# Gate logits from centred linear parts instead of from the normalised rows

### Which function is being tuned?

```python
def attn(x):                                   # x is layernorm(X)
    q, k, v = x @ Wq.T + bq, x @ Wk.T + bk, x @ Wv.T + bv
    scores = layernorm(q) @ layernorm(k).T / sqrt(128)
    out = sigmoid(scores - log(1024)) @ v
    return (out @ Wo.T + bo) * layerscale

def ffn(x):                                    # x is layernorm(X)
    logits = x @ gate_w.T + expert_bias        # 8 experts
    w, i = top_k(softmax(logits), 2)
    w = w / (sum(w) + 1e-6)
    out = sum over the two chosen experts of w * (gelu(x @ w_up[e].T) @ w_down[e].T)
    return layernorm(out) + x

X = X + layernorm(attn(layernorm(X)))
X = X + layernorm(ffn(layernorm(X)))
```

### What does the change do?

The logits are computed from linear parts. With r1 the reciprocal deviation of the input rows, r2 that of the attention output and r3 that of their sum, the logits are r3 * (x_std * (gate part of x) + r2 * (gate part of the output)) + expert bias, where the two gate parts are products with the centred gate matrix. The first rides as 8 more columns in the qkv product and lands beside V. The second rides as 8 more columns in the transposition of the attention output, which becomes a product with [identity, gates], 136 columns wide. Three tiles fit a PSUM bank, so `pj` has three rounds instead of two. The output's bias is added when the output leaves PSUM. The `nT` and `lg` pieces are gone. VectorE has new small operations for the logits. The places of the routing work in the plan move: for the first half, the choice goes to j = 4 of batch 2 and `rt` to j = 0 of batch 3; for the second half they go to expert steps 0, 1 and 2 and on; the second half's transfers start after 3 expert tiles instead of 6.

```diff
-    ROUTED_AT = 7
+    ROUTED_AT = 4
...
-            early = int(b == HB - 1)
-            return {1 + later: [("pj", b, 0)], 2 + later: [("pj", b, 1)], 7 - early: [("nT", b, 0), ("nT", b, 1), ("lg", b, 0)]}
+            return {1 + later: [("pj", b, 0)], 2 + later: [("pj", b, 1), ("pj", b, 2)]}
...
-            return {2 + later: [("std_qkp", b + 1)], 3 + later: [("scale_q", b + 1), ("residual", b - 1)], 4 + later: [("stats_n", b - 1)],
+            return {2 + later: [("std_qkp", b + 1)], 3 + later: [("scale_q", b + 1), ("residual", b - 1)], 4 + later: [("stats_n", b - 1), ("logits", b - 1)],
...
-            if j == BT - 2 and b == HB:
+            if j == 4 and b == HB:
                 plan += [("own", (w, 0), None) for w in CHOOSE]
-            if j == BT - 1 and b == HB:
+            if j == 0 and b == HB + 1:
                 plan += [("step", J, ("rt", 0, 0))] + [("own", (w, 0), None) for w in SLOTS[:3]]
-            if j == 0 and b == HB + 1:
+            if j == 1 and b == HB + 1:
                 plan += [("own", (w, 0), None) for w in SLOTS[3:]]
...
-        plan += [("step", NJ, s) for s in back(B - 2)[BT - 1]]
-
-        plan += [("step", NJ, s) for s in (("pj", B - 1, 0), ("pj", B - 1, 1))]
+
+        plan += [("step", NJ, ("pj", B - 1, g)) for g in range(3)]
...
-        plan += [("own", (name, B - 1), None) for name in LAST[:-2]]
-        work = {0: [("own", (LAST[-2], B - 1), None)], 1: [("own", (LAST[-1], B - 1), None)]}
-        work[2] = [("step", NJ, ("nT", B - 1, 0)), ("step", NJ, ("nT", B - 1, 1))]
-        work[3] = [("step", NJ, ("lg", B - 1, 0))]
-        work[5] = [("step", NJ, ("rt", HALVES - 1, 0))]
-        for name, i in zip(CHOOSE[:2] + SLOTS[:5] + CHOOSE[2:] + SLOTS[5:], (3, 4, 5, 6, 6, 7, 8, 9, 10)):
+        plan += [("own", (name, B - 1), None) for name in LAST[:-2] + ("logits",)]
+        work = {0: [("own", (LAST[-2], B - 1), None)], 1: [("own", (LAST[-1], B - 1), None)], 2: [("step", NJ, ("rt", HALVES - 1, 0))]}
+        for name, i in zip(CHOOSE[:2] + SLOTS[:5] + CHOOSE[2:] + SLOTS[5:], (0, 1, 2, 3, 3, 4, 5, 6, 7)):
...
-                elif kind == "nT":
-                    act.activation(xn2T[:, cols], W, ACT.Copy).then_inc(act_drained, 1)
...
-                        act.activation(oT[:, :], psO[:, :], ACT.Copy).then_inc(oT_ready, 1)
+                        act.activation(oT[:, :], psO[:, :], ACT.Identity, bias=b_proj[:, 0:1]).then_inc(oT_ready, 1)
...
-                    ins = pe.matmul(W[:, 0:3 * P], xT[:, g * P:(g + 1) * P], w_qkv[:, :], start=True, stop=True)
+                    ins = pe.matmul(W[:, 0:3 * P + E], xT[:, g * P:(g + 1) * P], w_qkv[:, :], start=True, stop=True)
...
                     pe.wait_ge(oT_ready, b + 1)
-                    for t in range(GT):
-                        tt = g * GT + t
-                        ins = pe.transpose(W[:, t * P:(t + 1) * P], oT[:, tt * P:(tt + 1) * P], ident[:, :])
-                elif kind == "nT":
-                    pe.wait_ge(xn2_ready, QG * b + g + 1)
-                    for t in range(GT):
-                        ins = pe.transpose(W[:, t * P:(t + 1) * P], XN2[:, b * BT + g * GT + t, :], ident[:, :])
-                elif kind == "lg":
-                    pe.wait_ge(act_drained, act_at[("nT", b, 1)])
-                    for t in range(BT):
-                        ins = pe.matmul(W[:, t * E:(t + 1) * E], xn2T[:, t * P:(t + 1) * P], gate_T[:, :], start=True, stop=True)
+                    n = P + E
+                    for i, t in enumerate(tiles_of_pj(g)):
+                        ins = pe.matmul(W[:, i * n:(i + 1) * n], oT[:, t * P:(t + 1) * P], ident_gate[:, :], start=True, stop=True)
...
+                elif name == "logits" and b >= 0:
...
+                    own.settle(dve, dve.tensor_tensor(lt[:, :, :], proj_gate[:, :, D:], over_gates(r_qkp[:, 2, :]), ALU.mult))
+                    own.settle(dve, dve.tensor_tensor(Lb, Lb, lt[:, :, :], ALU.add))
+                    own.settle(dve, dve.tensor_tensor(Lb, Lb, over_gates(r_nx[:, 0, 0:BT]), ALU.mult))
+                    own.settle(dve, dve.tensor_tensor(Lb, Lb, eb_row[:, :].unsqueeze(1).to_broadcast([P, BT, E]), ALU.add))
```

More of the change, by code:

```diff
@@ L102, in build_program @@
         wnat = sb("wnat", [P, 4, P])
-        w_half = sb("w_half", [P, 3 * P])
-        w_qkv = sb("w_qkv", [P, 3 * P])
+        w_half = sb("w_half", [P, 3 * P + E])
+        w_qkv = sb("w_qkv", [P, 3 * P + E])
         w_o = sb("w_o", [P, P])
         b_col = sb("b_col", [P, 5])
-        b_row = sb("b_row", [P, 4, P])
+        b_row = sb("b_row", [P, 3 * P + E])
+        b_proj = sb("b_proj", [P, 1])
         gate_nat = sb("gate_nat", [E, P])
-        gate_T = sb("gate_T", [P, E])
         eb_row = sb("eb_row", [P, E])
-        ident = sb("ident", [P, P])
+        ident_gate = sb("ident_gate", [P, P + E])
+        ident = ident_gate[:, 0:P]
         ones = sb("ones", [P, P])
@@ L123, in build_program @@
         QK = sb("QK", [P, BT, 2, P])
-        V = sb("V", [P, 2, BT, D])
+        v_gate = sb("v_gate", [P, 2, BT, D + E])
+        V = v_gate[:, :, :, 0:D]
         probs = sb("probs", [P, 2, S])
         oT = sb("oT", [P, S])
-        proj = sb("proj", [P, BT, D])
+        proj_gate = sb("proj_gate", [P, BT, D + E])
+        proj = proj_gate[:, :, 0:D]
+        lt = sb("lt", [P, BT, E])
+        x_std = sb("x_std", [P, BT])
         xn2T = sb("xn2T", [P, S])
@@ L184, in build_program @@
         TAIL = PARTS // 2
-        v_flat = V[:, :, :, :].rearrange("p a t d -> p (a t d)").rearrange("p (t k d) -> p t k d", k=TOPK, d=D)
+        v_flat = v_gate[:, :, :, :].rearrange("p a t d -> p (a t d)")[:, 0:2 * BT * D].rearrange("p (t k d) -> p t k d", k=TOPK, d=D)
         two = [buf[:, a * FP:(a + 1) * FP, :, :] for buf in (QK, v_flat) for a in range(2)]
@@ L276, in build_program @@
         plan = [("setup", -1, s) for s in (("wa", 0, 0), ("wv", 0, 0))] + [("own", ("stats_x", 0), None)]
-        plan += [("setup", -1, s) for s in (("xT", 0, 0), ("xT", 0, 1), ("wb", 0, 0), ("wc", 0, 0))]
+        plan += [("setup", -1, s) for s in (("xT", 0, 0), ("xT", 0, 1), ("gt", 0, 0), ("wb", 0, 0), ("wc", 0, 0))]
         plan += [("step", -1, ("qkv", 0, t)) for t in range(BT)]
         plan += [("own", ("std_qkp", 0), None)] + [("step", -1, s) for s in (("kT", 0, 0), ("kT", 0, 1))]
-        plan += [("own", ("scale_q", 0), None)] + [("step", -1, s) for s in (("qT", 0, 0), ("qT", 0, 1), ("gt", 0, 0), ("xT", 1, 0), ("xT", 1, 1))]
+        plan += [("own", ("scale_q", 0), None)] + [("step", -1, s) for s in (("qT", 0, 0), ("qT", 0, 1), ("xT", 1, 0), ("xT", 1, 1))]
         plan += [("own", ("stats_x", 1), None)]
@@ L285, in build_program @@
             plan.append(("scores", J, None))
-            if b > 0 and not (b == B - 1 and j == BT - 1):
+            if b > 0:
                 plan += [("step", J, st) for st in back(b - 1).get(j, [])]
@@ L326, in build_program @@
             final_beside.setdefault(BESIDE + n * (STEPS - 1 - BESIDE) // len(pieces), []).append(piece)
-        READERS = {"wa": "A", "gt": "V", "wv": "A", "wb": "A", "wc": "A", "xT": "A", "qkv": "V", "qT": "AV", "kT": "AV", "pj": "V",
-                   "nT": "A", "lg": "V", "wu": "A", "wd": "A", "rt": "V"}
+        READERS = {"wa": "A", "gt": "A", "wv": "A", "wb": "A", "wc": "A", "xT": "A", "qkv": "V", "qT": "AV", "kT": "AV", "pj": "V",
+                   "wu": "A", "wd": "A", "rt": "V"}
         steps = [s for _, _, s in plan if s is not None]
@@ L337, in build_program, with tiles_of_pj @@
             act_at[s], dve_at[s] = na, nd
+        def tiles_of_pj(g):
+            return range(3 * g, min(3 * g + 3, BT))
         def bank(s):
@@ L361, in _ @@
             sp.dma_start(X[:, 0:BT, :], x_t[:, 0:BT, :]).then_inc(x_loaded[0], 16)
+            sp.dma_start(gate_nat[:, :], gate_w).then_inc(gate_loaded, 16)
             for i, r in enumerate((bq, bk, bv, bo)):
@@ L364, in _ @@
             sp.dma_start(eb_row[:, :], expert_bias.rearrange("(a d) -> a d", a=1).to_broadcast([P, E])).then_inc(row_loaded, 16)
-            sp.dma_start(gate_nat[:, :], gate_w).then_inc(gate_loaded, 16)
             def load_batch(b):
@@ L473, in _ @@
             pool.memset(eps[:, :], LN_EPS)
+            pool.memset(b_row[:, 3 * P:], 0.0)
             pool.memset(t_eps[:, :, :, :], LN_EPS)
@@ L550, in act_step @@
                 elif kind == "wb":
-                    act.activation(b_row[:, :, :].rearrange("p a d -> p (a d)"), W[:, 0:4 * P], ACT.Copy).then_inc(act_drained, 1)
+                    act.activation(b_proj[:, :], W[:, 3 * P:3 * P + 1], ACT.Copy)
+                    act.activation(b_row[:, 0:3 * P], W[:, 0:3 * P], ACT.Copy).then_inc(act_drained, 1)
                 elif kind == "wc":
-                    act.activation(w_qkv[:, :], W[:, 0:3 * P], ACT.Copy).then_inc(act_drained, 1)
+                    act.activation(ident_gate[:, P:], W[:, 3 * P:3 * P + E], ACT.Copy)
```

(47 more changed lines are left out.)

### Where does the old version spend its time?

The page is one execution under the profiler, slowest core; times in us unless marked ns, Lnnn a source line. Parts: engine busy times, 40 slices in busy tenths (PEclk is TensorE's granted clock), DMA queues, the critical chain, the costliest instruction groups (busy, mean ns, idle before and its releaser), DMA issues.

```text
span 418.6 us, 7296 instructions
## 1 busy us (share of the span) xinstructions
PE 335.2 (80%) x2057; PEld 269.9 (64%) x2057; DVE 213.9 (51%) x1012; ACT 177.4 (42%) x403; POOL 145.3 (35%) x174
## 2 busy tenths in 40 slices
PE   4759999899898969999419999999989989993000
PEld 4345666466654547666319989999989989993000
DVE  3767660867156854865381861111111145772793
ACT  3554365246532651735506364343434333432440
POOL 3000000000000000377732267777777777553021
PEclk9968999999789986999858999999999999998555
DMA  5999301010101001013236466766966699655411
GB/s 145 276 186 191 79 1 52 2 48 2 50 0 50 2 0 50 15 59 137 66 59 146 145 213 201 241 213 227 208 227 224 214 277 320 204 175 176 137 50 50
DMA packets 66517, 53.54 MB, mean 128 GB/s; under 512 B 16328, under 2 KB 53200, under 8 KB 66480
## 3 DMA queue, kind: packets, MB, share of 16 engines
q1 hardware_dynamic: 61936, 43.70, 38.3%
q0 software_dynamic: 4544, 9.38, 6.8%
HBM read 15.95 MB, written 16.66 MB: 78 GB/s over the span
## 4 chain that ended last, share of the span: by engine, by line
PE 52%; DVE 18%; POOL 7%; ACT 7%; issue 6%; DMA 5%; SPq 2%; DVEq 0%; POOLq 0%
PE psS L773 15%; PE psO L782 14%; POOL sorted_x L495 7%; PE psO L757 6%; DMA xin<-sorted_x 3%; DVE QK L949 3%; PE psW L720 2%; PE psS L764 2%; PE psW L700 2%; ACT QK L577 2%; DVE V L951 2%; PE psS L661 2%; PE psS L659 2%; PE psS L660 2%; PE psW L694 2%
## 5 line engine op out<-in xcount | busy, mean ns | idle before, releaser
L495 POOL DMA_INDIRECT sorted_x<-rec,slots x64 | 61.7, 964 | 190.2 <-DVEq L1038 171.3
L502 POOL DMA_INDIRECT results<-yo,rows x78 | 76.1, 975 | 49.2 <-DVE yo L1068 22.9
L594 ACT ACTIVATE probs<-psS 128x512 f32<-128x512 f32 x78 | 46.6, 597 | 90.9 <-PE psS L773 89.7
L782 PE MATMUL psO<-wdn,probs 128*128 x624 | 83.4, 277 | 1.9 <-ACT probs L594 0.8
L773 PE MATMUL psS<-xe,w_tile 128*128 128x128 f32 x624 | 84.3, 279 | 0.2 <-ACT xe L597 0.2
L782 PEld LDWEIGHTS psO<-wdn,probs 128*128 128x128 f32 x624 | 76.1, 192 | 3.3 <-issue 3.1
L773 PEld LDWEIGHTS psS<-xe,w_tile 128*128 128x128 f32 x624 | 77.6, 196 | 0.4 <-issue 0.4
L1068 DVE COPY yo<-psO 128x128 f32<-128x128 f32 x78 | 22.7, 292 | 91.3 <-PE psO L782 83.2
L630 ACT ACTIVATE probs<-psS,neg_log_s,r_k 128x1024 f32<-128x1024 f32 x32 | 38.5, 1202 | 62.1 <-PE psS L661 62.1
L757 PE MATMUL psO<-probs,V 128*128 128x512 f32 x128 | 62.1, 610 | 0.0
L659 PE MATMUL psS<-qT_hi,kT_hi 128*128 128x512 f32 x64 | 37.9, 592 | 0.0
(11 more groups left out here) (192 smaller groups left out, 411.8 us busy)
## 6 DMA issues: line engine op xcount, KB each, us to landing
w_tile<-wup SPq DMA_DIRECT2D x78, 256.0 KB
sorted_x<-no_token SPq DMA_DIRECT2D x2, 2535.0 KB, 26.6
xin<-sorted_x SPq DMA_DIRECT2D x78, 64.0 KB
X<-in_L_attn_x_dram SPq DMA_DIRECT2D x4, 512.0 KB, 5.5
stage_up<-in_L_ffn_w_up_dram SPq DMA_DIRECT2D x8, 256.0 KB, 3.0
stage_dn<-in_L_ffn_w_down_dram SPq DMA_DIRECT2D x8, 256.0 KB, 3.2
QK<-results SPq DMA_DIRECT2D x4, 512.0 KB, 4.6
V<-results SPq DMA_DIRECT2D x4, 512.0 KB, 6.1
```

What stands on the lines that cost most here:

```text
L495: pool.indirect_dma_start(xs[h][:, :], bass.IndirectOffsetOnAxis(ap=slots[:, h, c, t:t + 1], axis=0), rec[:, h * HT + t, :], None).then_in ...
L502: pool.indirect_dma_start(zs_dram[h][:, :], bass.IndirectOffsetOnAxis(ap=rows[:, h, i:i + 1], axis=0), yo[:, t % OUTS, :], None).then_inc( ...
L594: act.activation(hT[:, t % 2, :], psU[:, t % 2, :], ACT.Gelu).then_inc(hT_ready, 1)
L782: ins = pe.matmul(psY[:, t % 2, :], hT[:, t % 2, c * P:(c + 1) * P], w, start=(c == 0), stop=(c == IC - 1))
```

### How long did it take before?

| | before |
|---|---|
| median of 3 runs | 417.13 us |
| profiled execution: its time, its span | 420.31 us, 418.6 us |
| TensorE (PE) busy | 335.2 us (80%) |
| VectorE (DVE) busy | 213.9 us (51%) |
| ScalarE (ACT) busy | 177.4 us (42%) |
| GpSimd (POOL) busy | 145.3 us (35%) |
| chain that ended last, largest shares | PE 52%, DVE 18%, POOL 7%, ACT 7% |
| granted TensorE clock, mean of the span | 0.905 |

### What was predicted before the run?

Bounds in turn: TensorE through attention, GpSimd's 32 indirect transfers holding the first expert tile, then 78 expert tiles at TensorE's pace. 417.1 - 9.2 (earlier transfers) - 2.7 (expert tiles) = 405.2 us; predicted 405, range 399 to 411.

### Faster or slower?

The kernel now needs 2.9% less time.

| | before | after |
|---|---|---|
| median | 417.94 us (4 runs, 416.09 to 419.82) | 406.55 us (4 runs, 403.97 to 407.65) |
| ratio to before | | 0.971, 95% interval 0.967 to 0.975 |
| profiled execution: its time, its span | 420.31 us, 418.6 us | 407.63 us, 405.8 us |
| span, mean granted TensorE clock | 0.905 | 0.928 |

The ratio stands for some 12.2 us (0.0292 x 417.94), between 10 and 14. First the page after: busy time of each engine, and the chain that ended last.

The account below looks back on a forecast made before the run.

Parts of the forecast that it names:

- The size of the two groups: Attention, batches 1 and 2: transposes of normalised rows and gate products leave TensorE, about 9 us and 9.4 us.
- What is given back: Up to batch 2's place: longer setup, 136-column products, third PSUM round and small VectorE operations return 2 us.
- The routing product's new place: Behind batch 3's first scores, taken to end at 174.47 us; minus 16.5 gives 158.0, first transfer near 164.6.
- The forecast for slower: Attention: TensorE waits for a busier VectorE, attention gains nothing, routing product 7.3 us later; 421.7 us, slower at 0.03.
- The move itself: First half's routing product moves from 167.22 us to behind batch 3's first scores, 7.3 us later as placed.
- a term of 2.7 us: Expert tiles: last batch's gate products (1.85 us) and transposes (about 0.9 us) leave, 2.7 us in all.
- TensorE's wait for the choice: Expert tiles, before the second half's routing product: this wait should stay; no size given.

### Why the prediction came out right, with wrong steps in it

**What the gain is.** The forecast was 405 us (399 to 411); 406.55 was measured, a ratio of 0.971. The main cause is that TensorE, in attention, no longer does the transposes of normalised rows and the gate products of batches 0 and 1, and above all no longer stands for what they read. With these pieces put back alone, at their old places and with all else as changed, the kernel took 426.88 us where the kernel before took 420.04 beside it: a ratio of 1.016 against 0.971, which is 19.1 us more than the changed kernel (give or take 2.8). The gain reaches the time through the 32 indirect transfers of the first half. These wait for the routing product, in which TensorE counts the chosen rows; they start at 163.24 instead of 173.81 us, still take 40.6 us, and the first expert product comes at 208.22 instead of 218.64 us. That is 10.4 of the 12.8 us between the two spans. With the pieces put back the transfers start at 178.99 us.

**The size of the two groups: right in the sum.** I took 9.4 us for the one in batch 2 and 9 us, by likeness, for the one in batch 1. From sigmoid to sigmoid around them, batch 2 shrank by 10.7 us (0.4 of it the routing product, which left this stretch too) and batch 1 by 8.3 us: 19.0 instead of 18.4. Put back in the changed kernel, they cost 11.3 and 6.7 us in the trace. I read the length of the place off the time line, waits and all, and not off the engine's busy time. Busy time at the full clock would have said 5.8 us (1.04 for the transposes and 1.85 for the products, twice). The runs split it: the same transposes and products on ready operands and with no reader of their banks cost 3.9 us by the times (ratio 0.980, 4.2 us in the trace); all the waits with a fraction of the work (one of four transposes, one of eight products) cost 10.5 us (ratio 0.996, 9.1 in the trace); and 4.7 of the trace's 18.0 us appear only when both are there. Behind the waits TensorE then works at a granted clock of 0.50, its lower level of 1.2 GHz; the mean from 100 to 180 us is 0.91 with both, 0.98 with the waits and 1.00 with the work. As each trace is one execution, and the shortest of ten for the waits alone, the split is good to a few us. The Trainium skill, "TensorE: Matmul & The Clock Gate", section "Part 1: The HAM clock gate (the "warmup" mystery)", says that the gate passes only half of the pulses until the engine has been busy; the trace agrees, with eight gate products in 3.55 us at 0.50 behind three waits and in 1.85 us at 1.00 behind none.

**What is given back: too small.** I allowed 2 us for a longer setup, a third PSUM round and more small VectorE operations. In the profiled execution it was 4.4 us up to the routing product: the first sigmoid of the scores, which ends the setup, was at 37.21 instead of 34.14 us, 3.1 us later, and the rest of attention gave back 1.3 us of the 19.0. So attention ran 14.6 us ahead at this point and not 16.5 (9.4 + 9 - 2 is 16.4): the return was too small by 2.4 us, the groups by 0.6 us. How much of it is the change's is open. In seven profiled kernels with the changed setup the first sigmoid lies between 34.93 and 37.21 us, and the changed kernel's own is the latest. Against the earliest, 0.8 us are left for the setup and 2.1 us for the return; but the kernel before has one profile, so its own spread is not known. One part was mis-sized for certain: I took the eight 136-column products as no dearer than 1.85 us, and they took 0.86 + 1.32 = 2.18 us, where the eight transposes before had taken 1.20.

**The routing product's new place: misread by one step.** The prediction put the product's new place, on the time line of before, behind scores that ended at 174.47 us. Counted by sigmoids, those were the second scores of batch 3; the first ended at 170.9 us, and behind the small piece of weight work that follows them the next work of TensorE began at 171.20, which was the product's place. This step failed, by 3.3 us. With the 14.6 us above it gives 156.6, and the product ran at 156.62. In the sum the two mistakes partly cancelled, by luck: 158.0 was predicted, first transfer at 164.6 instead of 163.24. The forecast for slower (a VectorE that TensorE waits for) inherits the misreading: its 421.7 us should have been 418.4. VectorE did get 5.2 us more work, but between the first scores and the end of attention TensorE waited 4.7 us for it, against 4.9 us before.

**The move itself: a cost, as reasoned.** The product and the slots behind it, put back one step in the changed kernel, gave 403.61 us, ratio 0.961 against 0.971 (4.1 us less, give or take 2.7), and 2.6 us less in the trace. The sum had counted 7.3 us for the move, of which the right scores leave 4.0. So the gain came in spite of this part of the change. VectorE's choice before it kept its new, earlier place in every run, so what that place is worth is not shown; in the changed kernel the chosen rows were ready at 153.70 us, 2.9 us before the product.

**The expert tiles: a term of 2.7 us, of which half is seen.** The removed transposes and gate products of the last batch did leave the first tiles, but TensorE's wait for the choice before the second half's routing product grew from 0.88 to 1.78 us, where I had said that it would stay. The first 39 tiles took 82.7 us before and 81.4 after (80.8 to 81.7 in the profiles of six further kernels, all without these pieces). The places of the second half's routing are not what did it: with the old ones the kernel took 407.0 us (ratio 0.967), and 81.2 us for these tiles. From the first expert product to the last the gain was 2.2 us, but runs that differ only in attention spread there from 157.3 to 161.6 us, so the part beyond the first 39 tiles is not shown.

### What carries over to other kernels?

Cost a piece of an in-order engine's list by the stretch that it holds the list, from the end of the piece before it to the normal pace of what follows, not by its busy time: here 5.8 us of work held it for 18 to 19 us. A gain on such an engine is worth what the next serial stage takes over from it, so look for that stage (here 40 us of indirect transfers) and for what starts it; letting TensorE wait 1.8 us to start the transfers sooner paid. And when a wait is to be taken away in a test, follow the buffer as well as the operand: a PSUM bank's copy behind other work in another engine's list is the same wait.

### What did the runs show of the hardware?

The first products with the qkv weights, in the setup, ran at two speeds in kernels whose setup has the same instructions. Changed kernel, then the kernel with the routing product one step earlier (TensorE's time line):

```profile
14.84 6.10 PE L707 MATMUL psW<-w_qkv,xT 128*128 128x392 f32 x10 [0.75 <-ACT w_qkv L559]
```

```profile
14.65 1.55 PE L707 MATMUL psW<-w_qkv,xT 128*128 128x392 f32 x4 [0.74 <-ACT w_qkv L559]
16.46 5.39 PE L707 MATMUL psW<-w_qkv,xT 128*128 128x392 f32 x12 [0.26 <-DVE v_gate L963]
```

That is 1.22 us a product for the first five against 0.9. Neither the granted clock nor the DMA share tells the two apart; this is the stretch of 14.8 to 21 us, first of the changed kernel and then of the other:

```profile
14.80:21.00 6.20, 6.10 (x10) 2.53 (x10) 2.92 (x8) 2.09 (x12) 0.00 (x0) 1.00 1.22 256
14.80:21.00 6.20, 5.69 (x15) 2.06 (x15) 4.50 (x12) 3.57 (x21) 0.00 (x0) 1.00 1.22 248
```

The Trainium skill, "TensorE: Matmul & The Clock Gate", section "Part 1: The HAM clock gate (the "warmup" mystery)", warns that such clock records have been seen to be unreliable; these rows would fit that, with products a third slower at the same 1.00, but what slowed them was not tested, so no run here shows that the record is wrong. One profile of a kernel can carry 2 us of this (first sigmoid at 34.93 to 37.21 us), so a point after the setup is the better origin for comparing traces.
